# A vision tower's second attention: another order of the tiles' steps on five engines

### What does this kernel compute?

```python
h = h + _L0_ffn_ref(_layernorm(h), ...)       # 8 expert rows per token, weighted and added
h = h + _L1_attn_ref(_layernorm(h), ...)
# _L1_attn_ref(x):
Q, K, V = x @ wq + bq, x @ wk + bk, x @ wv + bv
Q = Q.reshape(B * H, S, D)                    # no transpose: a head is 49 x 16 consecutive numbers
...                                           # K and V in the same way
attn = softmax(einsum('bqd,bkd->bqk', Q, K) / sqrt(D))
ctx = einsum('bqk,bkd->bqd', attn, V).reshape(B, S, E)
out = ctx @ wo + bo + x
out = (out - mean(out)) * rsqrt(var(out) + 1e-5) * gamma + beta
# then h = h + _L1_ffn_ref(_layernorm(h), ...)
```

### What does the change do?

No instruction is new and none is dropped; the order of the calls on all five engines differs. `load_values(t, im)` loads one image's values per call. For tiles 0 to 2 the combine, rows and projection of tile t + 2 stand at the end of turn t; from turn 3 on they are spread over the turn. `finish_stream` and `final_rows` are for tile t - 2 in place of t - 1, and `scale_heads` is the last step of VectorE's turn from turn 3 on.

```diff
             # SyncE
+            for t in range(2):
+                store_and_load(t)                      # store_qkv, load_queries_and_keys, load_values
+            for t in range(3):
+                move_results(t)
+                load_results(t)
+                store_and_load(t + 2)
-            for t in range(TILES):
+            for t in range(3, TILES):
                 if t + 2 < TILES:
                     store_qkv(t + 2)
                     load_queries_and_keys(t + 2)
                 move_results(t)
                 if t + 2 < TILES:
-                    load_values(t + 2)
+                    load_values(t + 2, 0)
                 load_results(t)
+                if t + 2 < TILES:
+                    load_values(t + 2, 1)
...
             # VectorE
-            for t in range(2):
-                combine(t)
-                statistics_of_stream(t)
-                new_rows(t)
-                add_qkv_bias(t)
-            combine(2)
-            statistics_of_stream(2)
-            new_rows(2)
-            for t in range(TILES + 1):
+            new_stream(0)                              # combine, statistics_of_stream
+            new_rows(0)
+            add_qkv_bias(0)
+            new_stream(1)
+            new_rows(1)
+            for t in range(TILES + 2):
                 if t < TILES:
                     key_pairs(t)
+                if 3 <= t < TILES - 2:
+                    new_rows(t + 2)
+                if t < TILES:
                     shift_scores(t)
-                if t + 2 < TILES:
+                if t == 0:
+                    add_qkv_bias(1)
+                if t >= 2:
+                    finish_stream(t - 2)
+                    final_rows(t - 2)
+                if 3 <= t < TILES - 2:
                     add_qkv_bias(t + 2)
-                if t + 3 < TILES:
-                    combine(t + 3)
-                    statistics_of_stream(t + 3)
-                if t >= 1:
+                if 3 <= t < TILES - 3:
+                    new_stream(t + 3)
+                if 1 <= t <= TILES:
                     add_residual(t - 1)
-                if t + 3 < TILES:
-                    new_rows(t + 3)
                 if t < TILES:
                     scale_heads(t)
-                if t >= 1:
-                    finish_stream(t - 1)
-                    final_rows(t - 1)
+                if t < 3:
+                    new_stream(t + 2)
+                    new_rows(t + 2)
+                    add_qkv_bias(t + 2)
+                if t == 2:
+                    new_stream(5)
...
             # ScalarE
             for t in range(TILES + 2):
                 if t < TILES:
                     copy_queries(t)
-                if t + 2 < TILES:
+                if t == 0:
+                    copy_rows(1)
+                if 3 <= t < TILES - 2:
                     copy_rows(t + 2)
                 if t < TILES:
                     exponentials1(t)
+                    load_table(ACT.Sqrt)
+                if t >= 2:
+                    root_of(t - 2, var_h, moments_h, dev_h, root_h)
+                if t < TILES:
+                    copy_probs1(t)
                 if 1 <= t <= TILES:
                     copy_results(t - 1)
-                if t < TILES:
-                    copy_probs1(t)
                 if t >= 2:
                     copy_final_rows(t - 2)
-                if t < TILES:
-                    load_table(ACT.Sqrt)
-                if t + 3 < TILES:
+                if 3 <= t < TILES - 3:
                     root_of(t + 3, var_n, moments_n, dev_n, root_n)
                 if 1 <= t <= TILES:
                     root_of(t - 1, var_z, moments_z, dev_z, root_z)
-                    root_of(t - 1, var_h, moments_h, dev_h, root_h)
+                if t < 3:
+                    root_of(t + 2, var_n, moments_n, dev_n, root_n)
+                    copy_rows(t + 2)
+                if t == 2:
+                    root_of(5, var_n, moments_n, dev_n, root_n)
                 if t + 1 < TILES:
                     load_table(ACT.Exp)
...
             # GpSimd
             for t in range(TILES + 2):
+                if t + 4 < TILES:
+                    gather(t + 4)
                 if t + 2 < TILES:
                     residual_rows(t + 2)
                 if t >= 2:
                     split_rows(t - 2)
-                if t + 4 < TILES:
-                    gather(t + 4)
...
             # TensorE
-            for t in range(2):
-                turn_rows1(t)
-                project_rows(t)
+            turn_rows1(0)
+            project_rows(0)
             for t in range(TILES + 2):
                 if t < TILES:
                     turn_queries_and_keys(t)
-                if t + 2 < TILES:
+                    score_pairs(t)
+                if t == 0:
+                    turn_rows1(1)
+                    project_rows(1)
+                if 3 <= t < TILES - 2:
                     turn_rows1(t + 2)
-                if t < TILES:
-                    score_pairs(t)
-                if t + 2 < TILES:
                     project_rows(t + 2)
-                if 1 <= t <= TILES:
-                    turn_results(t - 1)
                 if t < TILES:
                     turn_probs1(t)
                 if 1 <= t <= TILES:
-                    project_results(t - 1)
+                    turn_results(t - 1)
                 if t >= 2:
                     turn_final_rows(t - 2)
+                if 1 <= t <= TILES:
+                    project_results(t - 1)
                 if t < TILES:
                     attend(t)
                 if t >= 2:
                     route(t - 2)
+                if t < 3:
+                    turn_rows1(t + 2)
+                    project_rows(t + 2)
```

More of the change, by code:

```diff
@@ L548, in load_queries_and_keys, with load_values @@
                                      head_rows(t, im, n)).then_inc(qk_loaded[t % 2], 16)
-            def load_values(t):
+            def load_values(t, im):
                 if t >= 2:
                     sp.wait_ge(attended1, t - 1)
[L553 to L557, removed]
+                rows = head_rows(t, im, 2).rearrange("q (h o) d -> q h o d", o=2)
+                for o in range(2):
+                    sp.dma_start(VB[t % 2][SLOT * o:SLOT * o + SLOT, im, :, (HD + 1) * o:(HD + 1) * o + HD],
+                                 rows[:, :, o, :]).then_inc(v_loaded[t % 2], 16)
             def move_results(t):
@@ L571, in load_results, with store_and_load @@
                                  ctx_flat[t, im, :].rearrange("(q f) -> q f", f=D)).then_inc(cx1_loaded[t % 2], 16)
-            for t in range(2):
+            def store_and_load(t):
                 store_qkv(t)
                 load_queries_and_keys(t)
-                load_values(t)
-            for t in range(TILES):
+                for im in range(2):
+                    load_values(t, im)
+            for t in range(2):
[5 more added lines that the diff above has]
+            for t in range(3, TILES):
                 if t + 2 < TILES:
@@ L957, in statistics_of_stream, with new_stream @@
                 moments_of(H[:, t, :], stats_n, moments_n, var_n)
-            for t in range(2):
+            def new_stream(t):
                 combine(t)
                 statistics_of_stream(t)
-                new_rows(t)
-                add_qkv_bias(t)
-            combine(2)
-            statistics_of_stream(2)
-            new_rows(2)
-            for t in range(TILES + 1):
+            new_stream(0)
[4 more added lines that the diff above has]
+            for t in range(TILES + 2):
                 if t < TILES:
                     key_pairs(t)
+                if 3 <= t < TILES - 2:
+                    new_rows(t + 2)
+                if t < TILES:
                     shift_scores(t)
-                if t + 2 < TILES:
+                if t == 0:
[4 more added lines that the diff above has]
+                if 3 <= t < TILES - 2:
                     add_qkv_bias(t + 2)
-                if t + 3 < TILES:
-                    combine(t + 3)
-                    statistics_of_stream(t + 3)
-                if t >= 1:
+                if 3 <= t < TILES - 3:
+                    new_stream(t + 3)
+                if 1 <= t <= TILES:
                     add_residual(t - 1)
-                if t + 3 < TILES:
-                    new_rows(t + 3)
                 if t < TILES:
                     scale_heads(t)
-                if t >= 1:
-                    finish_stream(t - 1)
-                    final_rows(t - 1)
+                if t < 3:
[4 more added lines that the diff above has]
+                    new_stream(5)
             ve.wait_ge(sig_ready, 1)
@@ L1211, in copy_final_rows @@
                 nc.scalar.copy(logits1[:, t, :], psum[:, 7, D:D + E1]).then_inc(logits_copied, 1)
[L1213 to L1216, removed]
+            root_of(0, var_n, moments_n, dev_n, root_n)
+            copy_rows(0)
+            root_of(1, var_n, moments_n, dev_n, root_n)
```

### Where does the old version spend its time?

The page is one execution under the profiler, slowest core; times in us unless marked ns, Lnnn a source line. Parts: engine busy times, 40 slices in busy tenths (PEclk is TensorE's granted clock), DMA queues, the critical chain, the costliest instruction groups (busy, mean ns, idle before and its releaser), DMA issues.

```text
span 614.7 us, 9797 instructions
## 1 busy us (share of the span) xinstructions
PE 418.7 (68%) x3137; PEld 353.5 (58%) x3137; DVE 393.0 (64%) x959; ACT 242.1 (39%) x458; POOL 253.5 (41%) x245
## 2 busy tenths in 40 slices
PE   4858877797450799999994244555665444579992
PEld 3746645675240699999993112334443443479992
DVE  3658787787842399999995245766656443644542
ACT  0223413342331388888882002344342442422230
POOL 0001653456565355554441788554451101524420
PEclk9879778987755699999997567777775676689997
DMA  8940125311011489999984256655453411133201
GB/s 300 410 168 27 53 72 173 120 52 52 34 65 54 150 282 304 319 319 316 326 278 148 76 109 118 120 102 85 89 105 36 65 15 13 53 132 104 103 0 52
DMA packets 102236, 82.96 MB, mean 135 GB/s; under 512 B 69278, under 2 KB 74942, under 8 KB 102078
## 3 DMA queue, kind: packets, MB, share of 16 engines
q1 hardware_dynamic: 96062, 69.72, 38.4%
q0 software_dynamic: 6144, 12.87, 7.0%
HBM read 56.54 MB, written 29.94 MB: 141 GB/s over the span
## 4 chain that ended last, share of the span: by engine, by line
PE 44%; DVE 26%; issue 10%; DMA 7%; POOL 6%; ACT 4%; SPq 1%; DVEq 0%; POOLq 0%; ACTq 0%
PE psum L1379 35%; POOL spare L1312 4%; DVE H L879 4%; PE psum L1671 4%; PE psum L1497 2%; PE psum L1390 2%; DMA spare<-expert_results,slots 1%; ACT L1178 1%; DVE y_rows L821 1%; DMA ctx_flat<-CX 1%; DMA tok_b<-in_tok_b 1%; DVE N_low L826 1%; DVE stats L651 1%; DVE work L813 1%; DVE work L812 1%
## 5 line engine op out<-in xcount | busy, mean ns | idle before, releaser
L1282 POOL DMA_INDIRECT expert_rows<-row,slots x64 | 70.7, 1105 | 76.9 <-DVE slots L765 46.2
L1297 POOL TENSOR_TENSOR w_low<-gu_w,w_high 128x768 fp32r<-128x768 f32 x32 | 59.3, 1855 | 62.9 <-ACT w_high L1125 62.9
L1379 PE MATMUL psum<-N_high,w_high 128*128 128x256 f32 (+1 forms) x264 | 83.5, 316 | 1.8 <-POOL N_low L1330 1.1
L1379 PE MATMUL psum<-N_low,w_high 128*128 128x256 f32 (+1 forms) x264 | 80.6, 305 | 0.0
L1379 PE MATMUL psum<-N_high,w_low 128*128 128x256 f32 (+1 forms) x264 | 80.1, 304 | 0.0
L1312 POOL DMA_INDIRECT spare<-expert_results,slots x64 | 66.1, 1032 | 31.6 <-issue 18.2
L1379 PEld LDWEIGHTS psum<-N_high,w_high 128*128 128x128 f32 x264 | 51.6, 196 | 2.5 <-issue 2.4
L1379 PEld LDWEIGHTS psum<-N_low,w_high 128*128 128x128 f32 x264 | 51.7, 196 | 0.0
L1379 PEld LDWEIGHTS psum<-N_high,w_low 128*128 128x128 f32 x264 | 51.6, 195 | 0.0
L1379 PE MATMUL psum<-room,QK 32*64 32x98 f32 (+1 forms) x320 | 26.0, 445 | 27.9 <-ACT QK L1186 27.9
L879 DVE SCALAR_TENSOR_TENSOR H<-spare,weights,H 128x256 f32<-128x256 f32 x64 | 32.1, 501 | 18.0 <-DMA spare<-expert_results,slots 16.3
(11 more groups left out here) (208 smaller groups left out, 1089.4 us busy)
## 6 DMA issues: line engine op xcount, KB each, us to landing
gu_w<-in_gu_w SPq DMA_DIRECT2D x32, 384.0 KB, 4.2
expert_rows<-zeros SPq DMA_DIRECT2D x2, 4096.0 KB, 22.4
dn_w<-in_dn_w SPq DMA_DIRECT2D x32, 256.0 KB, 3.3
xrows<-expert_rows SPq DMA_DIRECT2D x32, 256.0 KB, 3.7
expert_results<-y_rows SPq DMA_DIRECT2D x32, 256.0 KB, 3.6
gu_w<-in_w SPq DMA_DIRECT2D x9, 384.0 KB, 3.0
room<-comb_flat SPq DMA_DIRECT2D x4, 784.0 KB, 4.6
patches<-in_patches SPq DMA_DIRECT2D x8, 384.0 KB, 3.0
```

What stands on the lines that cost most here:

```text
L1282: pool.indirect_dma_start(table, bass.IndirectOffsetOnAxis(ap=slots[:, t, k:k + 1], axis=0), row[t % 2][:], None, bounds_check=E0 * CAP - ...
L1297: nc.gpsimd.tensor_tensor(gu_low[u][:], gu_w[u][:].rearrange("p k n -> p (k n)"), gu_high[u][:].bitcast(F32), ALU.subtract).then_inc(gu_lo ...
L1379: mm = nc.tensor.matmul(dst, a, b, start=(n == 0), stop=(n == len(terms) - 1))
```

### What were the times without the change?

| | before |
|---|---|
| median of 3 runs | 616.23 us (615.11 to 619.21) |
| profiled execution | 616.51 us, span 614.7 us |
| TensorE matmul busy | 418.7 us (68%) |
| VectorE busy | 393.0 us (64%) |
| GpSimd busy | 253.5 us (41%) |
| ScalarE busy | 242.1 us (39%) |
| DMA, hardware queue | 38.4% of 16 engines |

### What was predicted before the run?

A ring through three engines, with gathers behind GpSimd's residual wait, was the bound. Tile 3 at 367 + 72 = 439 us, tile 7 at 493 against 500.05, gives 7 us: 616 - 7 = 609 us, in 600 to 618.

### Did it help?

Slower: a run takes 2.1% more time than it did.

| | before | changed |
|---|---|---|
| median of 4 runs | 617.72 us (615.11 to 619.67) | 630.33 us (628.71 to 632.63) |
| ratio, 95% interval | | 1.021 (1.0154 to 1.0265) |
| profiled span | 614.7 us | 630.8 us |
| TensorE matmul busy (granted clock) | 418.7 us (0.806) | 432.0 us (0.788) |
| VectorE busy | 393.0 us | 393.5 us |

The account below looks back on a forecast made before the run.

Parts of the forecast that it names:

- the first three tiles pay for the gain: Second attention, tiles 0 to 2: combine, rows, projection, bias of tile t+2 in series behind tile t's heads; 24, 22, 26 us.
- the extra combine: Third turn of the second attention: one more combine, at 4.13 us each, within the estimated 26 us.
- The later turns: Second attention from tile 3: VectorE's order remains, 15.5 us for tiles 3 and 4, 12 for tile 5, 11 for tile 6.
- GpSimd's 44.5 us of waits for the residual: Second attention: GpSimd waits for add_residual before the next eight gathers; issuing gather(t+4) first breaks this ring from tile 3.
- Tile 0: Start of the second attention: no longer waits for the second combine, scores at about 367 instead of 379 us.
- The end: Tail behind tile 7's scores: heads through memory, projection and routing keep their order and length.
- Tile 7: Last tile of the second attention: scores at 493 us, against 500.05 before.
- The prediction's own way to the other side: Serial first three turns 28 us each, late ones 17 to 18: 624 us; slower by over 1% had chance 0.10.

### Why was the prediction wrong?

The prediction was 609 us, faster; the kernel took 630.3 us, slower by 2%.

**The main cause.** The changed kernel is slower because in its first three turns the combine, rows, projection and bias of tile t+2 stand behind the heads of tile t (the last step of its attention), in one line, where in the kernel before the projection ran beside the softmax: in turn 1 it began 0.9 us behind the scores there, and 19.0 us behind them in the changed kernel. Turns 0 to 2 took 83.6 us against 50.7 before; the earlier start of tile 0 gave back 11.2 us of that. Both ways of testing it agree in kind: with the special front taken out and the later order used from tile 0, the kernel took 607.4 us, 23.0 us less; with the front alone put into the kernel before, it took 633.8 us, 16.3 us more.

**The mechanism was in the prediction, its size was not.** It said that the first three tiles pay for the gain, with turns of 24, 22 and 26 us. They took 24.2, 24.8 and 34.6 us: the forecast was 11.6 us too few, 8.6 of them in turn 2. There it counted the extra combine, that of tile 5, as 4 us. In turns 0 and 1 the next scores began 1.6 us behind the projection, in turn 2 10.1 us behind it, so the extra combine cost 8.5 us: ahead of it stood the bias with 0.96 us, it took 6.01 us itself, and behind it came its statistics and root, ScalarE's table load of 1.28 us and the copy of the queries. The scores of tile 3 need nothing of tile 5, but the fixed order of VectorE and ScalarE has tile 5's steps ahead of tile 3's keys and queries. A further 1.0 us is the projection, 5.50 us in place of 4.54, and the rest is missing in turn 1 as well (24.8 us against 22). A step moved into a series brings its followers on other engines with it; only its own duration was added.

**The later turns were read from VectorE alone.** The prediction took VectorE's 12.4 us of busy time and 3 us of waits for 15.5 us a turn, then 12 and 11: 54 us for turns 3 to 6. They took 17.0, 17.0, 14.9 and 13.3, together 62.2 us. The ring that sets them passes three engines: scores, transposes of rows, projection 5.42, bias 0.96, combine 4.12, statistics, residual, ScalarE's root, its table load 1.28, the query copy. Followed step by step, it gives 17.0 us. VectorE was busy 12.0, 12.0, 7.2 and 6.4 us in these four turns, so it was idle for 4.9 to 7.6 us in each, more than the 3 us of waits that were allowed.

**The gather was a bound, with a second one right behind it.** The prediction said that GpSimd's 44.5 us of waits for the residual held back the gathers and so the turn. The chain of the kernel before does pass there, from VectorE's residual through GpSimd and the gathers to the next combine (start us, us, what):

```profile
422.80 0.43 DVE Z L934
...
435.03 2.82 DMA spare<-expert_results,slots
437.88 0.49 DVE H L879
```

But VectorE waited only 1.85 us for these rows, and 1.57 us for those of the next turn. With only the gather moved to the front, the kernel gained 3.1 us (614.3 against 617.5 us), and GpSimd still waited 41.4 us. What was left was a second ring of 18 to 19 us, through projection, combine, the finishing of a tile and ScalarE's root. The gather's place is worth more once that ring is shortened: with the later order but the gather in its old place, the kernel took 617.4 us, with it first 607.4 us.

**What held.** Tile 0 was foretold to score at 367 us and did at 367.9. That the later turns get shorter was right, by 8.0 us in the changed kernel. The end was taken to keep its length; it grew from 27.7 to 29.4 us, and it is 29.4 us in both other kernels that finish tiles two turns late, too (with the later turns' order used from tile 0 on, the gather first or in its old place).

**The sum.** Tile 7 was to score at 493 us and did at 513.6: of the 20.6 us between, tile 0 has 0.9, the front 11.6 and the later turns 8.2. With only one of the two large terms wrong, the same sum would have given about 617 or 621 us, within 1% of the time before; the loss of 2% took both. The prediction's own way to the other side, serial turns of 28 us and late ones of 17 to 18 for 624 us, described what happened; a chance of 0.10 for slower was too low for a front whose 72 us were an estimate, with no row of the trace for a single serial turn.

### What carries over to other kernels?

A long wait of one engine costs no more than the wait that it causes behind it: look at what the consumer waits for (1.6 to 1.9 us a turn here), not at the producer's idle time (44.5 us). When steps move from beside other work to behind it, follow the whole ring through every engine, with table loads, copies and statistics, and do it for the worst turn. In a fixed order on each engine, look also at whose steps stand behind the moved one, though they need nothing of it. Where two rings have nearly the same length, shortening one shows little; the two halves of the later order gained 0 and 3 us alone and 10 us together.

### What did the runs show of the hardware?

One of the eight accumulations of the combine at the end of turn 2, an operation that reads two tensors in SBUF, took 2.38 us, while the median of the 22 between 430 and 470 us was 0.485 us. It began at 444.34 us, and through all of its excess GpSimd's operations on two tensors ran:

```profile
444.68 0.74 POOL L1346 TENSOR_TENSOR residual<-N,bo 128x256 f32<-128x256 f32 x1
445.36 0.73 POOL L1347 TENSOR_TENSOR H<-H,beta 128x256 f32<-128x256 f32 x1
446.04 0.89 POOL L1354 TENSOR_TENSOR N_low<-CXT,N_high 128x98 fp32r<-128x98 f32 x2
```

The last of them ends at 446.93 us, the stalled operation at about 446.7. It is not the only case: in each of the six traces three accumulations between 356 and 360 us took 0.82 to 0.90 us beside such operations, and every accumulation that ran beside none of them took at most 0.53 us. The gathers that GpSimd issues cost nothing: three of them ran from 378.56 us on beside the combine that began at 378.21 us, and it took 4.12 us. The Trainium skill, "SBUF — State Buffer", section "Who interferes with whom", says that a VectorE instruction with two SBUF inputs contends with a GpSimd instruction that reads SBUF, and not with one that only writes it; by that rule the trace agrees, with 2.38 us against 0.485.

TensorE's granted clock was 0.50 and 0.67 of full in the two 10 us stretches from 430 to 450 us of the changed kernel, in which it was busy 4.82 and 1.97 us (the first numbers after the length; the clock is the third from the end):

```profile
430.00:440.00 10.00, 4.82 (x8) 2.25 (x9) 3.69 (x10) 0.67 (x2) 4.61 (x5) 0.50 0.25 51
440.00:450.00 10.00, 1.97 (x8) 1.34 (x6) 7.93 (x14) 0.68 (x2) 6.88 (x9) 0.67 0.60 116
```

The projection that began at 435.87 us, behind 5.88 us of idle TensorE and two transposes, ran at the lower level of the clock, 1.2 GHz, to 440 us at least, and took 5.50 us; in the kernel before, the projection at 450.80 us took 4.54 us, where the granted clock was 0.79. The idle time does not settle it alone: one turn earlier the projection came behind 6.83 us of idle TensorE and took 4.29 us, at a granted clock of 0.79 from 410 to 420 us, and with the serial front put alone into the kernel before, the projection of turn 2 took 4.50 us. So the slower projection cost about 1 us in the longest turn, and what decided the level of the clock there is not shown.
